# An audio tower layer on eight cores: new instruction orders, FFN in four one-row steps, one-pass layer norms, stores in two pieces, few idle matmuls

## The chip, the cores and the metric

The kernel runs on the 8 cores of one Trainium2 chip. Each core takes 4 of the 32 sequences ("rows" below) and no data passes between cores. The time is that of the slowest core, in microseconds (us) on the device. Engines: TensorE (PE, matmuls; PEld are its weight loads), VectorE (DVE), ScalarE (ACT), GpSimd (POOL); SyncE (SP) issues most DMAs.

## The reference

Per sequence x is 250x128. A sum over e is over 8 experts; only the structure that is computed is kept.

```python
h = conv1d(sign(x), sign(kernel), taps=3, VALID)          # 248 x 64
h = (h + bias - moving_mean) * rsqrt(moving_var + 1e-3) + beta
u = layernorm(layernorm(h)) * ln1_g + ln1_b
q, k, v = split(u @ qkv_w + qkv_b)
p = softmax(q @ k.T + rel_bias) * scale                    # 248 x 248, bias_table[m - n]
h = h + layernorm((p @ v) @ proj_w + proj_b) * ln2_g + ln2_b
xn = layernorm(h)
gate = top2(xn @ Wg.T + bg); w = softmax(gate)             # 2 of 8 experts
h = h + sum_e combine[e] * (relu(xn @ W1[e].T + b1[e]) @ W2[e].T + b2[e])
```

All 8 experts are computed densely (hidden 256), weighted by combine, which is zero for six of them.

## The kernel before

There are no loops over data on the chip. Each engine has one list of small steps (Python functions that issue one to a few instructions), written out by hand at the end of its block, and the engines meet only in semaphores. What sets the time is therefore the order of these lists.

**Tiling.** The 248 positions of a sequence are two tiles of 124.
**FFN.** It runs in steps of rows, `STEP_ROWS = (1, 2, 1)`: three steps, the middle one with two rows in 496 columns. In a step `w1(n)` makes the n-th of 16 blocks of 128 hidden units (two matmuls, with w_hi and w_lo), `relu(n)` on ACT or DVE copies it from its bank into a tile hid, and `w2(m)` (`w2_last` for the last pair of experts) multiplies it with W2: two experts side by side, 64 output columns each, and two blocks k of hidden units for each pair. The hid tiles are shared by all steps, so `relu` also waits for the second layer of the step before (`wait_step_before`). `gate(s)` to `combine(s)` find the two experts, `comb_T(s)` transposes the weights, ACT copies them (cT), and SP's `combine_out(s)` writes them to DRAM (c_dram) and reads them back four times as broadcasts over 64 partitions (cbc). `weigh(i)` on DVE needs a pair's product y and cbc and gives prod; POOL adds pairs (`add_products`, `add_last`); `out_all`, or `out_first` and `out_last` for the last row, transpose and add the sum back on PE; `finish` adds the residual; `store` writes.

**Banks.** `BANKS` (L47) lists for each of PE's 8 output banks which products use it and in what order. `free(name)` (L309) makes PE wait until the bank's product before has been copied out, and then issues `warm` idle matmuls of 256 columns (L307, `keep_busy`), which compute nothing that is used.

**Loads.** SP issues chan (batch norm and attention weights), the four rows of x one by one, rowp (row parameters, broadcast to 128 partitions), w1 (1 MB in two loads on one semaphore) and w2; ACT issues part (parameters by partition) and the two pieces of the Hankel table, 112 and 12 rows. `w1_high(c)` on ACT rounds an eighth of w1 and `w1_low(c)` on POOL makes the rest of it.

The start of ACT's list, as written:

```python
inv_rows_out(); qkv_weights_out(); attn_weights_out(); centre_in(0); centre_in(1); z_T_out(0)
centre_in(2); w1_high(0); keys_out(0); centre_in(3); values_out(0); z_T_out(1); w1_high(1); exps(0)
```

## Time and profile before

| what | value |
|---|---|
| median of 3 runs | 77.45 us (76.98 to 77.49) |
| the profiled execution, its own time | 77.43 us |
| its span (first to last instruction, slowest core, core 0) | 75.2 us |
| spans of the 8 cores | 73.1 to 75.2 us |
| busy: PE, DVE, ACT, POOL | 68.5, 46.0, 35.4, 24.4 us |
| PE matmul instructions, of them idle ones | 507, 128 |
| HBM read, written | 4.70 MB, 0.29 MB |

The profile is one execution on the slowest core; all positions are microseconds from the span's start. Busy time of PE holds the idle matmuls as well. Matmuls are pipelined: the start of the next one says more than the modelled end of one. Line numbers are those of the listing; where a helper issues (ACT's copies from a bank are all L529), the names tell the step. In the profile buffer numbers are left out, so w_hi is any piece of w1_hi, hid any hidden tile, cbc any step's broadcast weights; a releaser in brackets is what the idle time before an instruction ended with.

### The profile page before, as it was taken

What the parts mean: (1) busy time and instruction counts of PE and PEld (TensorE: products, weight loads), DVE (VectorE), ACT (ScalarE), POOL (GpSimd) and SP (SyncE); (2) the same over time, 40 slices, a digit from 0 to 9 for tenths busy, and PEclk for the clock granted to TensorE, in tenths of its full rate; (3) what the DMA queues carried; (4) which work ended last, traced back from release to release, by engine and by line L of the source; (5) the groups of instructions that cost most, each with busy time, mean ns of one, the idle gap of its engine ahead of it and who ended that gap; (6) DMA issues with size and microseconds to landing.
All of it is one profiled execution on the core that took longest, in us unless ns stands there. A gap on an engine that the chain in (4) does not pass through costs nothing.

```text
span 75.2 us, 1683 instructions; the slowest of 8 cores (73.1 to 75.2 us)
## 1 busy us (share of the span) xinstructions
PE 68.5 (91%) x507; PEld 51.9 (69%) x507; DVE 46.0 (61%) x230; ACT 35.4 (47%) x100; POOL 24.4 (32%) x41
## 2 busy tenths in 40 slices
PE   5995999992999999999999999999999999999900
PEld 4783778871888889889777797544873369965900
DVE  4207731960232677999998499967546378965510
ACT  0701014344688689448937499921593006930000
POOL 2120008592600377763433030030510478003300
PEclk9999999999999999999999999999999999999999
DMA  1895498951000000000000004413890154100021
GB/s 10 215 194 122 91 230 209 211 102 44 0 4 0 0 4 9 0 0 0 0 0 0 0 17 108 130 41 98 227 207 13 51 151 88 22 0 0 1 60 40
DMA packets 4253, 5.08 MB, mean 68 GB/s; under 512 B 1497, under 2 KB 3990, under 8 KB 4118
## 3 DMA queue, kind: packets, MB, share of 16 engines
q1 hardware_dynamic: 3950, 4.59, 26.9%
q10 hardware_dynamic: 296, 0.40, 2.0%
q8 instruction: 4, 0.07, 0.5%
q14 instruction: 3, 0.02, 0.1%
HBM read 4.70 MB, written 0.29 MB: 66 GB/s over the span
## 4 chain that ended last, share of the span: by engine, by line
PE 70%; DMA 18%; SPq 4%; ACT 1%; issue 1%; DVE 0%
PE bank L452 19%; DMA w_raw<-in_w1T 18%; PE bank L438 11%; PE bank L439 10%; PE bank L307 9%; PE bank L379 4%; PE bank L397 4%; PE bank L386 2%; SPq L268 2%; PE bank L481 2%; PE bank L364 2%; PE bank L371 2%; PE bank L407 1%; PE bank L417 1%; SPq L291 1%
## 5 line engine op out<-in xcount | busy, mean ns | idle before, releaser
L307 PE MATMUL bank<-const-bfloat16-1.0 128*128 128x256 bf16 x128 | 22.1, 289 | 2.1 <-ACT kk L529 1.4
L595 ACT ACTIVATE hid<-bank,part 128x248 f32<-128x248 f32 (+1 forms) x32 | 15.9, 538 | 8.2 <-PE bank L439 7.8
L307 PEld LDWEIGHTS bank<-const-bfloat16-1.0 128*128 128x128 bf16 x128 | 12.2, 106 | 6.6 <-ACT kk L529 1.6
L452 PE MATMUL bank<-hid,w_sb 128*64 128x248 f32 (+1 forms) x104 | 15.2, 428 | 0.0
L438 PE MATMUL bank<-xT,w_hi 128*128 128x256 f32 (+1 forms) x48 | 14.6, 330 | 0.0
L439 PE MATMUL bank<-xT,w_lo 128*128 128x256 f32 (+1 forms) x48 | 14.0, 316 | 0.0
L620 POOL TENSOR_TENSOR rstd<-vin,half 124x2 f32<-124x2 f32 x12 | 8.3, 704 | 10.8 <-DVE vin L763 8.4
L452 PEld LDWEIGHTS bank<-hid,w_sb 128*64 128x64 f32 x104 | 6.6, 136 | 6.4 <-issue 3.0
L438 PEld LDWEIGHTS bank<-xT,w_hi 128*128 128x128 f32 x48 | 9.0, 188 | 1.2 <-issue 0.4
L898 DVE TENSOR_SCALAR hid<-bank,part 128x248 f32<-128x248 f32 (+1 forms) x16 | 8.7, 553 | 1.1 <-PE bank L439 1.0
L439 PEld LDWEIGHTS bank<-xT,w_lo 128*128 128x128 f32 x48 | 9.0, 188 | 0.4
L635 POOL TENSOR_TENSOR w_lo<-w_raw,w_hi 128x256 fp32r<-128x256 f32 x8 | 5.8, 732 | 6.5 <-ACT w_hi L547 6.5
L907 DVE SCALAR_TENSOR_TENSOR prod<-bank,part,cbc 128x248 f32<-128x248 f32 (+1 forms) x9 | 4.9, 558 | 4.4 <-PE bank L452 3.5
L649 POOL TENSOR_TENSOR acc<-prod 128x248 f32<-128x248 f32 (+1 forms) x3 | 2.7, 886 | 13.6 <-DVE prod L907 13.6
L785 DVE CUSTOM_DVE_ANT_0 s_sb<-bank,hankel 124x248 f32<-124x248 f32 x8 | 3.3, 410 | 5.5 <-PE bank L379 5.5
L379 PE MATMUL bank<-kk,zT 65*124 65x248 f32 x16 | 4.7, 371 | 0.0
L630 POOL TENSOR_TENSOR hb<-h,rowp 124x128 f32<-124x128 f32 x4 | 1.9, 466 | 7.7 <-DMA rowp<-in_by_row 7.3
L571 ACT ACTIVATE prob<-s_sb,smin 124x248 f32<-124x248 f32 x8 | 4.0, 499 | 0.8 <-DVE smin L785 0.7
L649 POOL TENSOR_TENSOR acc<-acc,prod 128x248 f32<-128x248 f32 (+1 forms) x3 | 2.7, 895 | 4.1 <-DVE prod L907 4.1
L547 ACT ACTIVATE w_hi<-w_raw 128x256 fp32r<-128x256 f32 x8 | 3.1, 408 | 1.9 <-DMA w_raw<-in_w1T 1.9
L397 PE MATMUL bank<-v,pT 124*124 124x64 f32 x32 | 3.9, 265 | 0.0
L529 ACT ACTIVATE pT<-bank 124x248 f32<-124x248 f32 x8 | 3.0, 379 | 1.7 <-PE bank L386 1.7
(103 smaller groups left out, 97.5 us busy)
## 6 DMA issues: line engine op xcount, KB each, us to landing
w_raw<-in_w1T SPq DMA_DIRECT2D x2, 512.0 KB, 12.2
cbc<-c_dram SPq DMA_DIRECT2D x8, 124.0 KB, 3.6
cbc<-c_dram SPq DMA_DIRECT2D x4, 248.0 KB, 5.0
w_sb<-in_w2T SPq DMA_DIRECT2D x1, 512.0 KB, 14.1
x_in<-in_x SPq DMA_DIRECT2D x4, 125.0 KB, 5.4
out<-o SPq DMA_DIRECT2D x4, 62.0 KB
part<-in_by_part ACTq DMA_DIRECT2D x1, 206.0 KB, 2.7
hankel<-in_table_rev ACTq DMA_DIRECT2D x1, 162.8 KB, 5.0
```

The source lines that it names most:

```text
L307: nc.tensor.matmul(ps[:, 0:256], idle[:, 0:128], idle, start=True, stop=True)
L379: fills(nc.tensor.matmul(ps[0:T, 0:SEQ], zT[:, b, j * T:(j + 1) * T], kk[b][:], start=True, stop=True), f"s{i}")
L397: last = nc.tensor.matmul(ps[0:T, j * C:(j + 1) * C], pT[b][:, k, j * T:(j + 1) * T], v[b][:, k, :], start=(k == 0), stop=(k == NJ - 1))
L438: nc.tensor.matmul(ps[:, 0:NW[s]], w1_hi[:, col:col + 128], xT[s][:], start=True, stop=False)
L439: fills(nc.tensor.matmul(ps[:, 0:NW[s]], w1_lo[:, col:col + 128], xT[s][:], start=False, stop=True), f"w1_{n}")
L452: last = nc.tensor.matmul(ps[C * e2:C * e2 + C, 0:cols.stop - cols.start], w2_sb[:, 2 * pair + e2, k, :], hid[2 * slot + e2][:, cols], sta ...
L595: drains(nc.scalar.activation(hid[2 * slot + e2][:, 0:N[s]], product(f"w1_{n}")[:, 0:N[s]], ACT.Relu, bias=b1_sb[:, 2 * expert + k:2 * exp ...
L620: nc.gpsimd.tensor_tensor(rstd[i][b][:], vin[i][b][:], half[:, 0:NJ], ALU.pow).then_inc(s_pow[i], 1)
L635: nc.gpsimd.tensor_tensor(w1_lo[:, cols], w1_raw[:, cols], w1_hi[:, cols].bitcast(F32), ALU.subtract).then_inc(s_w1l, 1)
L649: nc.gpsimd.tensor_tensor(acc[i][:], one[:], other[:], ALU.add).then_inc(s_acc, 1)
L898: drains(nc.vector.tensor_scalar(hid[2 * slot + e2][:, 0:N[s]], product(f"w1_{n}")[:, 0:N[s]], b1_sb[:, 2 * expert + k:2 * expert + k + 1] ...
L907: drains(nc.vector.scalar_tensor_tensor(prod[i][:], product(f"y{i}")[:, 0:N[s]], b2_sb[:, pair:pair + 1], cbc[s][:, pair, :], ALU.add, ALU ...
```

## The change

**Orders and banks.** All five lists and the bank table are new. On ACT the first `w1_high` comes after the first two exponentials and on POOL the first `power` before the residuals. PE takes the w1 products of a step out of sequence and mixes those of different rows; w2 takes a whole pair of experts (both k) at a time.

**FFN.** Four steps of one row each. Every step has hid tiles of its own, so `wait_step_before` goes. 64 w1 products of 248 (computed as 256) columns instead of 32 of 248 and 16 of 496, four gate and combine steps instead of three, each with a DRAM write and four broadcasts of 124 KB. The steps' broadcasts are issued in the order 0, 1, 3, 2.

**Layer norms.** The input norm's subtraction moves from ACT into one DVE instruction per tile that subtracts and multiplies; the FFN norm does the same into xn (the buffer of y2), and `x_high` and `x_low` become a cast and a subtraction over both tiles.

**Loads and stores.** Rows 1 to 3 of x in one load on one semaphore; w1 in two column halves with a semaphore each; rowp moves from SP to ACT behind the Hankel table; every store in two pieces of 112 and 12 rows.

**Idle matmuls.** 26 at the start, 3 before `attn_weights`, 6 before `conv(1)`: 35 instead of 128.

```diff
-STEP_ROWS = (1, 2, 1)
+STEP_ROWS = (1, 1, 1, 1)
+W1_LOADS = 2
-    "pT7 cT0 cT1 out3".split(),
+    "xT2 w1_38 w1_33 w1_52 w1_48 w1_19 y8 w1_54".split(),
...
+        xn = y2
-        hid = [sb(f"hid{i}", [128, max(N)]) for i in range(2 * SLOTS)]
+        hid = [sb(f"hid{i}", [128, N[i // (2 * SLOTS)]]) for i in range(STEPS * 2 * SLOTS)]
...
-                sp.dma_start(out_rows[b], o_sb[b][:]).then_inc(s_out, 16)
+                sp.dma_start(out_rows[b][0:HANKEL_ROWS], o_sb[b][0:HANKEL_ROWS]).then_inc(s_out, 16)
+                sp.dma_start(out_rows[b][HANKEL_ROWS:T], o_sb[b][HANKEL_ROWS:T]).then_inc(s_out, 16)
...
-            for b in range(NB):
-                load_x(b)
-            sp.dma_start(rowp[:], by_row_in.partition_broadcast(128)).then_inc(s_row, 16)
-            for lo in (0, C):
-                sp.dma_start(w1_raw[lo:lo + C, :], w1T).then_inc(s_w1, 16)
+            sp.dma_start(x_in[:, 0, :], x[:, 0, :]).then_inc(s_x0, 16)
+            sp.dma_start(x_in[:, 1:NB, :], x[:, 1:NB, :]).then_inc(s_x, 16)
+            for i in range(W1_LOADS):
+                cols = slice(i * E * HID // W1_LOADS, (i + 1) * E * HID // W1_LOADS)
+                for lo in (0, C):
+                    sp.dma_start(w1_raw[lo:lo + C, cols], w1T[:, cols]).then_inc(s_w1[i], 16)
             sp.dma_start(w2_sb[:], w2T).then_inc(s_w2, 16)
-            for s in range(STEPS):
-                combine_out(s)
-            for b in range(NB):
-                store(b)
+            combine_out(0); combine_out(1); combine_out(3); combine_out(2); store(0); store(1); store(3); store(2)
...
+            act.dma_start(rowp[:], by_row_in.partition_broadcast(128)).then_inc(s_row, 16)
-                act.wait_ge(s_w1, 32)
+                act.wait_ge(s_w1[c * W1_LOADS // W1_CHUNKS], 32)
...
-                wait_step_before(dve, s, slot)
-                drains(nc.vector.tensor_scalar(hid[2 * slot + e2][:, 0:N[s]], product(f"w1_{n}")[:, 0:N[s]],
+                drains(nc.vector.tensor_scalar(hid[n][:], product(f"w1_{n}")[:, 0:N[s]],
...
+            def normalise(i, b, dst):
+
+                dve.wait_ge(s_ag[i], b + 1)
+                dve.wait_ge(s_pow[i], b + 1)
+                for j in range(NJ):
+                    mean, inv_dev = moment(i, b, j)
+                    last = nc.vector.tensor_scalar(dst[:, j, :], ln_source(i, b)[:, j, :], mean, inv_dev,
+                                                   ALU.subtract, ALU.mult)
+                return last
```

ACT before, from the combined attention weights (kkW, vW) to the copy of row 0's keys (kk0); centred are the subtractions of the first layer norm, w1_hi a piece of the rounded w1:

```order
L539 ACTIVATE kkW<-bank7 65x65
L541 ACTIVATE vW<-bank7,rowp 65x64
L555 ACTIVATE centred0_0<-h0,mv0_0 124x64 x2
L555 ACTIVATE centred0_1<-h1,mv0_1 124x64 x2
L529 ACTIVATE zT<-bank7 64x248
L555 ACTIVATE centred0_2<-h2,mv0_2 124x64 x2
L547 ACTIVATE w1_hi<-w1_raw 128x256
L529 ACTIVATE kk0<-bank6 65x248
```

ACT after, the same place and on to the first piece of w1_hi (prob are the exponentials, pT the transposed ones):

```order
L524 ACTIVATE kkW<-bank0 65x65
L526 ACTIVATE vW<-bank0,rowp 65x64
L514 ACTIVATE zT<-bank0 64x248
L514 ACTIVATE kk0<-bank0 65x248
L514 ACTIVATE v0<-bank3 124x128
L514 ACTIVATE zT<-bank1 64x248
L546 ACTIVATE prob0,rsum0<-s_sb0,smin0 124x248
L514 ACTIVATE kk1<-bank1 65x248
L546 ACTIVATE prob1,rsum0<-s_sb1,smin1 124x248
L514 ACTIVATE pT0<-bank2 124x2x124
L514 ACTIVATE v1<-bank0 124x128
L532 ACTIVATE w1_hi<-w1_raw 128x256
```

The piece of w1_hi has moved from ahead of the keys' copy to behind the first two exponentials, the copy of pT0 and the values of row 1.

SP before, from the first write of combine weights (cT to c_dram) with its broadcasts (cbc) to the first store:

```order
L273 DMA c_dram0<-cT0 16x124
L279 DMA cbc0<-c_dram0 64x2x248 x4
L273 DMA c_dram1<-cT1 32x124
L279 DMA cbc1<-c_dram1 64x2x496 x4
L273 DMA c_dram2<-cT2 16x124
L279 DMA cbc2<-c_dram2 64x2x248 x4
L284 DMA out<-o0 124x2x64
```

SP after, from the same place:

```order
L265 DMA c_dram0<-cT0 16x124
L271 DMA cbc0<-c_dram0 64x2x248 x4
L265 DMA c_dram1<-cT1 16x124
L271 DMA cbc1<-c_dram1 64x2x248 x4
L265 DMA c_dram3<-cT3 16x124
L271 DMA cbc3<-c_dram3 64x2x248 x4
L265 DMA c_dram2<-cT2 16x124
L271 DMA cbc2<-c_dram2 64x2x248 x4
```

There is one write more, all are of one row, and step 3 goes ahead of step 2.

PE before, in the last step, from the last two w1 products to the first pair of experts in the second layer (hid0 to hid3 give y8):

```order
L438 MATMUL bank3<-xT2,w1_hi 128x256
L439 MATMUL bank3<-xT2,w1_lo 128x256
L452 MATMUL bank6<-hid0,w2_sb 64x248
L452 MATMUL bank6<-hid1,w2_sb 64x248
L452 MATMUL bank6<-hid2,w2_sb 64x248
L452 MATMUL bank6<-hid3,w2_sb 64x248
```

PE after, near the end of the list: y9 (hid36 to hid39) and then the last three w1 products, w1_54, w1_30 and w1_46, and the last pair of row 0 (`w2_last(0)`, of whose four rows one is shown):

```order
L442 MATMUL bank4<-hid36,w2_sb 64x248
L442 MATMUL bank4<-hid37,w2_sb 64x248
L442 MATMUL bank4<-hid38,w2_sb 64x248
L442 MATMUL bank4<-hid39,w2_sb 64x248
L429 MATMUL bank7<-xT3,w1_hi 128x256
L430 MATMUL bank7<-xT3,w1_lo 128x256
L429 MATMUL bank3<-xT1,w1_hi 128x256
L430 MATMUL bank3<-xT1,w1_lo 128x256
L429 MATMUL bank6<-xT2,w1_hi 128x256
L430 MATMUL bank6<-xT2,w1_lo 128x256
L442 MATMUL bank0<-hid12,w2_sb 64x248
```

The first of these w1 products takes bank 7, which y8 of step 2 used before it; the bank table's line in the diff shows that order. On DVE the weighing of y8 stands behind those of y6 and y12.

## Rows read from the trace of the kernel before

**Rows 1.** The page, 40 equal slices: granted TensorE clock in tenths.
```profile
PEclk9999999999999999999999999999999999999999
```

**Rows 2.** The chain that ended last, whole span, share by line.
```profile
by line: PE bank L452 19.4%; DMA w_raw<-in_w1T 18.2%; PE bank L438 10.8%; PE bank L439 9.8%; PE bank L307 8.8%; PE bank L379 4.5%; PE bank L397 4.3%; PE bank L386 2.3%; SPq L268 2.2%; PE bank L481 2.1%; PE bank L364 1.7%; PE bank L371 1.5%;
```

**Rows 3.** The same chain in order of time: start us, us, what.
```profile
4.28 13.69 DMA w_raw<-in_w1T
```

**Rows 4.** PE by time: start us, us, operation, [idle before <-releaser].
```profile
0.78 5.06 PE L307 MATMUL bank<-const-bfloat16-1.0 128*128 128x256 bf16 x32 [0.78 <-PEq L990]
...
7.50 0.47 PE L344 MATMUL bank<-kq,xs 128*124 128x64 bf16 x6
...
18.73 0.39 PE L307 MATMUL bank<-const-bfloat16-1.0 128*128 128x256 bf16 x2 [1.37 <-ACT kk L529]
18.96 0.58 PE L379 MATMUL bank<-kk,zT 65*124 65x248 f32 x2
...
34.99 0.37 PE L438 MATMUL bank<-xT,w_hi 128*128 128x256 f32 x1
...
62.31 0.28 PE L439 MATMUL bank<-xT,w_lo 128*128 128x256 f32 x1
...
65.81 0.28 PE L439 MATMUL bank<-xT,w_lo 128*128 128x256 f32 x1
66.02 3.60 PE L452 MATMUL bank<-hid,w_sb 128*64 128x248 f32 x32
69.55 1.08 PE L481 MATMUL bank<-part,total 128*124 128x64 f32 x8
...
70.90 0.60 PE L491 MATMUL bank<-part,prod 128*124 128x64 f32 x4
```

**Rows 5.** DVE by time, the first stage.
```profile
6.06 0.29 DVE L722 TENSOR_SCALAR xs<-x_in 128x250 bf16<-128x250 f32 x1 [2.32 <-DMA x_in<-in_x]
...
8.50 0.29 DVE L728 TENSOR_TENSOR h<-bank,inv_row 124x128 f32<-124x128 f32 x1 [0.35 <-PE bank L350]
...
13.58 0.43 DVE L775 TENSOR_TENSOR z<-centred,rstd 124x128 f32<-124x128 f32 x1
```

**Rows 6.** POOL by time, the first stage.
```profile
11.45 0.45 POOL L630 TENSOR_TENSOR hb<-h,rowp 124x128 f32<-124x128 f32 x1 [7.31 <-DMA rowp<-in_by_row]
```

**Rows 7.** ACT by time, first piece of w_hi and first exponential.
```profile
18.00 0.42 ACT L547 ACTIVATE w_hi<-w_raw 128x256 fp32r<-128x256 f32 x1 [1.95 <-DMA w_raw<-in_w1T]
...
20.60 0.50 ACT L571 ACTIVATE prob<-s_sb,smin 124x248 f32<-124x248 f32 x1 [0.72 <-DVE smin L785]
```

**Rows 8.** Busy us of each engine in three stretches, PEclk, DMA share, GB/s.
```profile
20.60:33.96 13.36, 13.36 (x111) 11.74 (x109) 8.87 (x45) 9.68 (x34) 6.41 (x10) 1.00 0.01 2
33.03:52.51 19.48, 19.48 (x136) 14.05 (x135) 16.95 (x117) 12.63 (x34) 4.37 (x7) 1.00 0.14 38
72.00:75.20 3.20, 0.00 (x0) 0.00 (x0) 0.00 (x0) 0.00 (x0) 0.00 (x0) 1.00 0.22 49
```

**Rows 9.** SP's queue by time, from the first combine write on.
```profile
42.40 0.34 SPq L273 DMA_DIRECT2D c_dram<-cT  x1
43.77 3.64 SPq L279 DMA_DIRECT2D cbc<-c_dram  x4
...
50.19 2.52 SPq L279 DMA_DIRECT2D cbc<-c_dram  x4
53.11 0.31 SPq L273 DMA_DIRECT2D c_dram<-cT  x1
57.95 2.52 SPq L279 DMA_DIRECT2D cbc<-c_dram  x4
```

**Rows 10.** DMA issues by line, KB each, median us from issue to landing.
```profile
cbc<-c_dram SPq DMA_DIRECT2D x8, 124.0 KB, 3.6
...
x_in<-in_x SPq DMA_DIRECT2D x4, 125.0 KB, 5.4
```

**Rows 11.** Who SP's queue waited for: us in total, times, longest.
```profile
SPq L78 <- DMA out<-o: 2.7, 1, 2.7
```

More of the change, by code:

```diff
@@ L136, in audio_tower @@
         rstd = [[sb(f"rstd{i}_{b}", [T, NJ]) for b in range(NB)] for i in range(3)]
-        centred = [[sb(f"centred{i}_{b}", [T, NJ, C]) for b in range(NB)] for i in range(3)]
         z = [sb(f"z{b}", [T, NJ, C]) for b in range(NB)]
@@ L172, in audio_tower @@
         drained = [sem(f"bank{b}_drained") for b in range(len(BANKS))]
-        s_x = [sem(f"x_loaded{b}") for b in range(NB)]
+        s_x0 = sem("first_x_row_loaded")
+        s_x = sem("other_x_rows_loaded")
         s_chan = sem("channel_parameters_loaded")
@@ L177, in audio_tower @@
         s_hank = [sem(f"hankel_loaded{i}") for i in range(2)]
-        s_w1 = sem("w1_loaded")
+        s_w1 = [sem(f"w1_loaded{i}") for i in range(W1_LOADS)]
         s_w2 = sem("w2_loaded")
@@ L197, in audio_tower @@
         s_pow = [sem(f"ln{i}_rstd_ready") for i in range(3)]
-        s_ctr = [sem(f"ln{i}_centred") for i in range(3)]
+        s_xn = sem("xn_ready")
         s_hb = sem("hb_ready")
@@ L248, in row_columns @@
             return slice(first, first + SEQ)
-        def wait_step_before(eng, s, slot):
-            if s > 0 and slot // 2 < PAIRS - 1:
-                wait_filled(eng, f"y{PAIRS * (s - 1) + slot // 2}")
-            elif s > 0:
-                for b in ROWS_OF[s - 1]:
-                    wait_filled(eng, f"last{b}")
         def moment(i, b, j):
@@ L506, in _ @@
-            values(2, warm=2); prob_T(3, warm=2); scores(4, warm=2); scores(5, warm=2); attend(1, warm=2)
-            keys(3, warm=2); values(3, warm=2); prob_T(4, warm=2); prob_T(5, warm=2); scores(6, warm=2)
-            scores(7, warm=2); x_T(0); attend(2, warm=2); gate(0); prob_T(6, warm=2); w1(0); w1(1); prob_T(7, warm=2)
-            w1(2); w1(3); w1(4); w2(0); attend(3, warm=2); x_T(1); w2(1); w1(5); w1(6); w1(7); w1(8); w1(9); w2(2)
-            x_T(2); comb_T(0); w2(3); gate(1); w1(10); w1(11); w1(12); w1(13); w1(14); w1(15); w1(16); w1(17); w1(18)
@@ L516, in _ @@
-            out_first(3); out_last(3)
+            qkv_weights(); attn_weights(warm=3); inv_rows(); conv(0); shift(0); conv(1, warm=6); shift(1); conv(2)
+            conv(3); z_T(0); shift(3); shift(2); keys(0); values(0); z_T(1); scores(0); scores(1); keys(1)
+            values(1); z_T(2); prob_T(0); scores(3); prob_T(1); z_T(3); scores(2); attend(0); keys(2); keys(3)
+            prob_T(2); values(2); scores(4); scores(6); scores(7); values(3); scores(5); prob_T(3); prob_T(4)
+            attend(1); prob_T(5); prob_T(6); x_T(0); prob_T(7); attend(2); w1(14); w1(7); w1(8); gate(0); attend(3)
@@ new lines, in _ @@
+            w1(5); w1(4); w1(0); w1(3); w1(1); w1(6); w1(9); w1(10); w1(12); w1(2); w1(15); w1(13); w1(11); x_T(1)
+            w2(0); w2(2); w1(29); gate(1); comb_T(0); w1(16); w1(31); w1(28); w1(17); w1(27); w1(22); w1(21); w1(23)
+            w1(26); w1(18); x_T(2); w2(1); w1(38); w1(41); w1(39); x_T(3); w1(35); w1(33); gate(2); w1(32); w1(49)
+            w1(58); w1(63); w1(52); w1(57); w1(56); gate(3); w1(50); w1(55); w1(40); w1(48); w1(44); comb_T(1)
+            w1(51); w1(34); w1(61); w1(47); w1(36); w1(25); w1(19); w1(37); w1(20); w1(42); w2(12); comb_T(3)
@@ L946, in _ @@
[L946 to L949 removed]
+            bn_variance(); bn_bias_less_mean(); ln_matrix(); gate_weights(); bn_diagonals(); sign(0); kernel_signs()
```

189 lines of the change are left out of this document (81 added, 108 removed).

## The prediction

> **What bounds it now.** I read the page first. TensorE (PE) is the busiest engine in every part, at its full granted clock (2.4 GHz, 1.00) in all 40 slices [rows 1], but a quarter of its matmuls are idle ones, so I went on to the chain that ended last. It runs through PE for nearly all of its later part, and idle matmuls (L307) are 8.8% of it, 6.6 us of 75.2 [rows 2]. Its first quarter is a load: w1, issued at 4.28, lands 13.69 us later [rows 3], and only then does ScalarE (ACT) make the first piece of w_hi, at 18.00 [rows 7]. The time lines then give three stretches: the start, to the first score matmul at 18.96; attention, to the first matmul of the FFN at 34.99; the FFN and the output sums, to 71.50, the end of the matmuls that begin at 70.90 [rows 4]. After these come the last addition, store and landing, 3.7 us to the end of the span.
>
> **What the sum starts from.** The profiled execution took 77.43 us, a span of 75.2 and 2.2 around it; the median of the runs shown is 77.45, so no correction is due. Each term below is a difference to it. About 1% (0.8 us) is what a measurement of this kernel can tell from no change.
>
> **The start: 18.96 becomes 12.9, -6.1 us.** Three waits go.
> First, ACT sat idle for 1.95 us ahead of the w1 piece, which took another 0.3 before the copy of row 0's keys behind it could go [rows 7]. After the change keys, values, the next transpose and the first two exponentials stand ahead of the piece. PE itself waited 1.37 us for that copy [rows 4].
> Second, z of row 0. The sign of row 0 starts at 6.06 in both [rows 5]. Then 0.45 for two signs, and 1.0 from the conv's first matmul to h (7.50 to 8.50) [rows 4, 5]: h at 7.5. Statistics take 0.3. The next instruction of VectorE (DVE) now waits for three rows in one load. Single rows landed some 5.4 us after an issue [rows 10], the last of them issued near 2.6; I take 8.3, between 7.0 and 9.1. Moments and variance end at 8.9. The power on GpSimd (POOL) stood behind a residual that waited 7.31 us for the row parameters and ended at 11.9 [rows 6]; now the power is first and ends at 9.6. The subtraction no longer goes through ACT: two DVE instructions make z by 10.1, where it was made from 13.58 to 14.01 [rows 5]. That is 3.9 us.
> Third, idle matmuls between z and scores, which go with the first wait. From z at 10.1, transposition and copy 0.85, keys and copy 1.1: 12.05. The transposition of row 1 stands ahead of the score and its z needs a power of its own, which makes it 12.4, and I allow 0.5 for latencies between engines: 12.9. Bounds: 12.0, if the three rows land early, and 14.5, if they, or the row parameters that are now third on ACT's queue, come late.
>
> **Attention: 16.0 becomes 13.5, -2.5 us.** PE loses the idle pairs (23 between first score and x_T(0), two matmuls in 0.23 us, 5.2 in all) [rows 4], but ACT then sets the pace. From the first exponential at 20.60 [rows 7] to the end of xT of row 0 it worked 9.68 of 13.36 us [rows 8]. Between the same two ends it now has 1.8 us more: two exponentials with their sums at 0.6, a copy of pT and a piece of w_hi at 0.3. The first exponential should come 1.6 us after the first score as before; 1.6 and 11.5 give 13.1 for xT, against 15.0. The first w1 matmul also waits for a copy of pT in its bank: 13.5. The ends are 13.1 and the 16.0 of before.
>
> **The FFN's matmuls, -1.1 us.** PE ran without a pause from 34.99 to 71.50: 36.5 us. Fifteen w1 outputs took 3.50 us (62.31 to 65.81), so one is 0.233 and 64 are 14.9; one of two rows cost two of these. A row's second layer takes 3.53 (66.02 to 69.55), so four 14.1, and each of some 8 starts behind other work 0.13: 15.1. Output sums 2.5, and transpositions, gates, the last attention and combine 2.9 [rows 4]. Sum 35.4.
> **What feeds them, +0.9.** From x_T(0) to the last combine transposition DVE ran 117 instructions in 16.95 of 19.48 us, 0.145 each, and ACT 34, 0.37 each [rows 8]. The same part of the new order has 138 on DVE and 54 on ACT: by these means 20.0 us on both, beside 20.6 us of matmuls. Shorter layer norms are in this count, and the fourth gate step and the relus of single rows, which is why it grows. Three nearly full engines in fixed orders hold each other up: between 0 and +3 us; I take 0.9.
>
> **The combine weights, +5.9 us: a new wait.** Each step's weights go to DRAM and come back in four broadcasts, all on SP's queue. Write to first broadcast is 1.37 us on an empty queue (42.40 to 43.77) and four issues take 2.52, but the last write, issued right behind broadcasts, held SP for 4.84 us (53.11 to 57.95) [rows 9]. Those were four of 248 KB. With 124 KB the fourth lands about 3.6 after its own issue [rows 10], so a write behind it should take 3.1 from the end of the issues. Steps 1, 3 and 2 now follow each other: 1.4 + 2.5 + 3.1 + 2.5 + 3.1, then 3.7 until the first two broadcasts of step 2 have landed and 0.45 for weigh(8): 16.75 us after the copy of cT1.
> PE comes sooner. The copy of cT1 stands on ACT behind gate_exp(3), about 2.5 us ahead of comb_T(3); from there to w1(54) PE has 7 pairs of experts in the second layer, 7 w1 and 2 small transpositions, 8.4 us. w1(54) takes bank 7 after y8, so it waits for weigh(8): 16.75 - 10.9 = 5.9 us. Queued behind it are three w1, five pairs of experts and all output sums, 7.7 us of PE, and DVE's and POOL's last sums wait for those. Ends: 0, and +7 if each write waits as long as the one of before.
>
> **The end, -0.7 us.** With nothing but a store of 124 rows in flight the DMA share is 0.22 [rows 8], as if a few of the 16 engines worked, and the last store takes 2.7 us to land [rows 11]. In pieces of 112 and 12 rows I expect 1.0 less for the landing and 0.3 more for an issue. Ends: +0.3 and -1.3.
> The Trainium skill (DMA: Bandwidth & Descriptors, "Rules for kernel authors") says not to split a transfer over disjoint groups of partitions, since the pieces share the same engines and serialize. By that rule this term would be +0.3 and the sum 74.8; the share of 0.22 is why I do not follow it.
>
> Sum: 77.4 - 6.1 - 2.5 - 1.1 + 0.9 + 5.9 - 0.7 = 73.8 us.
>
> **Idle matmuls as a cover.** Of 128, 35 stay. The 32 at the start took 5.06 us, 0.158 each, against 0.115 at 18.73 [rows 4]: 1.4 us more than at speed, though the slice shows 1.00 there. The 1.37 us of idleness ahead of 18.73 left the clock at 1.00 [rows 1, 4]. By that nearest row I put the clock at 0; the other end is +1.4 in the new wait.
> The Trainium skill (TensorE: Matmul & The Clock Gate, "HAM oscillation — how this bites in real kernels") says that waits between bursts of matmuls bring the array back to half its clock. By that rule the wait before w1(54) alone would make the sum 75.2, and rival C follows from it too.
>
> **The rivals.**
> A, the forecast, 73.8.
> B, step 2's weights come in time, or half so. For it: a write on an empty queue takes only 1.37 us, 1.7 less for each of the two behind broadcasts, and PE may come later by waits of its own. With half the wait 70.9, with none 67.9.
> C, slower: the granted clock falls to half (1.2 GHz) in attention. PE has 8.9 us of real matmuls there (14.1 to x_T(0) less 5.2 of idle ones). At half clock 17.8, against 12.0 by which x_T(0) is due otherwise: +5.8, 79.6. It costs from the point where a third of that work runs at half, and the kernel is slower than before from three quarters on. Against it: every slice at 1.00. For it: nearly all of this cover goes, and the first 32 ran slowly.
> D, the fixed orders hold each other more: attention stays at 16.0 (+2.5) and the three-row load comes 0.8 later: 77.1, no change. For it: DVE was at 87% of the middle stretch already [rows 8].
>
> **Chances.** A 0.42, B 0.25, C 0.15, D 0.18. Faster: 0.40 of A, all of B, 0.09 of D, together 0.74. No change: 0.02 of A and 0.08 of D, 0.10. Slower: C and 0.01 of D, 0.16. The range runs from 69.0 (the lowest part of B left out) to 78.8 (most of C left out).
>
> **What would show it.** First score near 12.9; z of row 0 near 10.1; no wait of ACT for w1 ahead of the keys. First w1 matmul some 13.5 us after the first score, ACT nearly full in between. SP's queue: the writes of steps 1, 3 and 2 about 5.6 us apart. PE idle for 4 to 6 us before a w1 matmul that DVE's prod releases, some 8 us before PE's end. The last store landing in under 2 us. Wrong would be: a granted clock under 1.00 between 13 and 30 us, no idle PE in the last 20 us, or a first score after 14.5.

## The result, and the profile after

The changed kernel takes 93.8 us (median of 4 executions, 93.1 to 96.5) where the kernel before takes 77.5 on the same chip: a ratio of 1.210, 95% interval 1.199 to 1.221. It is 16.3 us slower. I had forecast 73.8 with a range to 78.8, and gave "slower" 0.16. In some executions of any of these kernels, the one before included (82.8 us in one of its four here), cores of a die show a lower clock and the time is longer; the ratios with an interval leave such executions out, the medians do not.

The profiled execution took 93.25 us, a span of 91.4. The page first: its busy times, and TensorE's granted clock in 40 slices of 2.3 us.

```profile
PE 78.9 (86%) x471; PEld 63.0 (69%) x471; DVE 46.5 (51%) x251; ACT 37.5 (41%) x109; POOL 24.8 (27%) x43
PE   6978799999999999999999999999993403999930
PEclk9999955555555555555599999999999955558996
```

Against [rows 1], 1.00 throughout, the clock is at half (1.2 GHz) in 15 slices after the start and in four near the end. TensorE is busy all the same: at half clock a sparse engine looks full. The stretches of the slowest core, with us, PE busy (instructions), clock, DMA share and GB/s:

```profile
12.50:37.20 24.70, 24.55 (x96) 0.50 0.14 32
37.20:45.40 8.20, 8.20 (x40) 0.50 0.01 2
45.40:70.00 24.60, 23.89 (x192) 1.00 0.22 54
70.00:76.80 6.80, 1.06 (x8) 0.72 0.36 111
76.80:83.00 6.20, 6.17 (x28) 0.50 0.01 4
```

PE by time, the same core (start, us, operation, idle before it and its releaser), beside [rows 4]:

```profile
12.49 0.61 PE L348 MATMUL bank<-part,z 124*64 124x124 f32 x2
14.16 1.09 PE L355 MATMUL bank<-zT,kkW 65*65 65x248 f32 x2
...
16.19 1.86 PE L370 MATMUL bank<-kk,zT 65*124 65x248 f32 x4
...
34.84 0.67 PE L398 MATMUL bank<-id_r,xhl 124*128 124x124 f32 x2
...
37.25 0.56 PE L429 MATMUL bank<-xT,w_hi 128*128 128x256 f32 x1
...
45.77 0.28 PE L429 MATMUL bank<-xT,w_hi 128*128 128x256 f32 x1
45.89 0.28 PE L430 MATMUL bank<-xT,w_lo 128*128 128x256 f32 x1
...
71.27 1.06 PE L442 MATMUL bank<-hid,w_sb 128*64 128x248 f32 x8 [1.87 <-DVE prod L879]
76.83 0.58 PE L429 MATMUL bank<-xT,w_hi 128*128 128x256 f32 x1 [4.50 <-DVE prod L879]
...
78.41 5.90 PE L442 MATMUL bank<-hid,w_sb 128*64 128x248 f32 x32
...
87.15 0.60 PE L468 MATMUL bank<-part,total 128*124 128x64 f32 x4
```

Cut where the prediction cuts, the two spans differ by:

| stretch | before | after | difference | forecast |
|---|---|---|---|---|
| start, to the first score | 18.96 | 16.19 | -2.8 | -6.1 |
| attention, to the first w1 | 16.03 | 21.06 | +5.0 | -2.5 |
| FFN and sums, to the end of the matmuls | 36.5 | 50.5 | +14.0 | +5.7 |
| last addition, store, landing | 3.7 | 3.7 | 0.0 | -0.7 |

The third row can be split. The two waits are 1.87 and 4.50, 6.4 in all. The 8.2 us from 37.2 to 45.4 ran at half clock; e1 below does the same instructions at full clock in 4.5: +3.7. The 32 matmuls at 78.41 took 5.90 us against 3.60 for as many in [rows 4], and three w1 outputs 1.58 against 0.72 behind 45.4: +3.2. What is left is 37.2, against the forecast's 35.4 and 0.9: +0.9.

SP's queue shows the chain that the new wait hangs on, as foreseen from [rows 9]: the first broadcast follows the write by 3.9 and 3.1 us where other broadcasts are under way, and by 1.4 where none are (2.2 for the first step's, from 49.27 to 51.47).

```profile
59.09 0.33 SPq L265 DMA_DIRECT2D c_dram<-cT  x1
60.49 2.48 SPq L271 DMA_DIRECT2D cbc<-c_dram  x4
63.01 0.57 SPq L265 DMA_DIRECT2D c_dram<-cT  x1
66.92 2.48 SPq L271 DMA_DIRECT2D cbc<-c_dram  x4
69.44 0.57 SPq L265 DMA_DIRECT2D c_dram<-cT  x1
72.49 2.48 SPq L271 DMA_DIRECT2D cbc<-c_dram  x4
```

### The profile page after: what moved, and what is told of

It reads as the page before. It is cut to its first block, busy times and chain, and to the rows that moved or that the text cites. A ratio compares the mean times of both kernels' runs of the same rounds, so it can differ in the third digit from the quotient of the medians.

```text
span 91.4 us, 1658 instructions; the slowest of 8 cores (86.3 to 91.4 us)
## 1 busy us (share of the span) xinstructions
PE 78.9 (86%) x471; PEld 63.0 (69%) x471; DVE 46.5 (51%) x251; ACT 37.5 (41%) x109; POOL 24.8 (27%) x43
## 4 chain that ended last, share of the span: by engine, by line
PE 58%; DMA 22%; SPq 7%; ACT 6%; issue 1%; DVE 1%
PE bank L442 11%; DMA x_in<-in_x 9%; DMA c_dram<-cT 9%; PE bank L370 7%; PE bank L388 7%; PE bank L429 7%; PE bank L430 6%; SPq L271 6%; ACT hid L569 5%; PE bank L355 4%; DMA cbc<-c_dram 3%; PE bank L377 3%; PE bank L362 3%; PE bank L335 2%; PE bank L348 2%; PE bank L341 2%
## 5 line engine op out<-in xcount | busy, mean ns | idle before, releaser
L569 ACT ACTIVATE hid<-bank,part 128x248 f32<-128x248 f32 x47 | 19.7, 466 | 20.2 <-PE bank L430 20.1
L429 PE MATMUL bank<-xT,w_hi 128*128 128x256 f32 x64 | 20.4, 343 | 4.5 <-DVE prod L879 4.5
L442 PE MATMUL bank<-hid,w_sb 128*64 128x248 f32 x128 | 17.7, 424 | 1.9 <-DVE prod L879 1.9
L429 PEld LDWEIGHTS bank<-xT,w_hi 128*128 128x128 f32 x64 | 14.6, 228 | 6.7 <-DVE prod L879 4.9
L430 PE MATMUL bank<-xT,w_lo 128*128 128x256 f32 x64 | 18.8, 316 | 0.0
L430 PEld LDWEIGHTS bank<-xT,w_lo 128*128 128x128 f32 x64 | 14.6, 228 | 0.0
L870 DVE TENSOR_SCALAR hid<-bank,part 128x248 f32<-128x248 f32 x17 | 7.9, 472 | 7.3 <-PE bank L430 7.2
L298 PE MATMUL bank<-const-bfloat16-1.0 128*128 128x256 bf16 x35 | 6.3, 350 | 1.7 <-PEq L964 0.8
L388 PEld LDWEIGHTS bank<-v,pT 124*124 124x124 f32 x32 | 7.2, 326 | 0.7 <-ACT pT L514 0.5
L298 PEld LDWEIGHTS bank<-const-bfloat16-1.0 128*128 128x128 bf16 x35 | 4.2, 126 | 3.3 <-issue 0.7
```

The costliest lines, as they stand in the source:

```text
L298: nc.tensor.matmul(ps[:, 0:256], idle[:, 0:128], idle, start=True, stop=True)
L388: last = nc.tensor.matmul(ps[0:T, j * C:(j + 1) * C], pT[b][:, k, j * T:(j + 1) * T], v[b][:, k, :], start=(k == 0), stop=(k == NJ - 1))
L429: nc.tensor.matmul(ps[:, 0:NW[s]], w1_hi[:, col:col + 128], xT[s][:], start=True, stop=False)
L430: fills(nc.tensor.matmul(ps[:, 0:NW[s]], w1_lo[:, col:col + 128], xT[s][:], start=False, stop=True), f"w1_{n}")
L442: last = nc.tensor.matmul(ps[C * e2:C * e2 + C, 0:cols.stop - cols.start], w2_sb[:, 2 * pair + e2, k, :], hid[2 * (SLOTS * s + slot) + e2] ...
L569: drains(nc.scalar.activation(hid[n][:], product(f"w1_{n}")[:, 0:N[s]], ACT.Relu, bias=b1_sb[:, 2 * expert + k:2 * expert + k + 1]), f"w1_ ...
```

## The experiments

Theory 1: the loss is mainly TensorE's granted clock, which fell because the idle matmuls that covered the gaps were taken out; the new wait ahead of w1(54) is a second loss. Theory 2: the new orders and the steps of one row hold the engines up, whatever the clock. The base e1 is the changed kernel with the idle matmuls put back. First score, attention and clock below are those of the slowest core of the profiled execution, and the range of all executions stands behind the median. The first score differs from core to core of one execution (15.1 to 17.9 in the changed kernel, 16.9 to 19.0 in the one before), so a difference under some 1 us in that column says nothing; attention is alike on cores with the same clock, to 0.1 us.

| run | median us (range) | first score | attention | clock at half |
|---|---|---|---|---|
| before | 77.5 (77.0 to 77.5, one 82.8) | 18.96 | 16.0 | nowhere |
| after | 93.8 (93.1 to 96.5) | 16.19 | 21.1 | 12 to 46 us, and behind the wait |
| e1 all idle back | 88.2 (87.4 to 88.4) | 18.18 | 16.5 | 68 to 77 us, behind the wait |
| e2 idle in the start | 92.3 (91.4 to 94.5) | 16.98 | 19.8 | 19 to 43 us, behind the wait |
| e3 idle in attention | 93.4 (92.4 to 96.1) | 21.24 | 20.8 | 10 to 30 us, behind the wait |
| e4 before, few idle | 86.4 (83.7 to 86.5) | 16.95 | 20.5 | 15 to 50 us |
| e5 writes on ACT | 84.65 (84.4 to 85.7) | 18.59 | 16.5 | behind the wait, shorter |
| e6 one idle a step | 87.1 (85.6 to 88.0) | 18.39 | 14.2 | behind the wait |
| e7 loads undone | 87.8 (87.4 to 89.6) | 17.29 | 16.5 | behind the wait |
| e8 order of the end | 85.0 (84.6 to 85.9) | 17.86 | 16.5 | last 3 us of matmuls |
| e9 combined, lighter cover | 97.5 (92.3 to 98.4) | 18.36 | 26.0 | 12 to 46 us, end |
| e10 after, end mended | 91.9 (91.8 to 92.1) | 17.50 | 21.1 | 10 to 47 us, last 6 us of matmuls |
| e11 as e9, one store | 97.6 (92.8 to 97.8) | 18.30 | 24.7 | 11 to 42 us, end |
| e12 idle in the wait | 87.0 (86.3 to 87.5) | 17.39 | 16.5 | 66 to 72 us |
| e13 end mended, light | 84.45 (84.1 to 84.8) | 18.65 | 16.5 | last 2 us of matmuls |
| e14 before, w1 later | 77.2 (76.9 to 77.6, one 84.9) | 18.18 | 16.0 | nowhere |
| e15 e1, one store | 88.4 (87.6 to 91.5) | 17.80 | 16.5 | behind the wait |
| e16 after, loads undone | 92.6 (92.3 to 92.7) | 16.12 | 21.1 | 10 to 44 us, behind the wait |
| e17 e14, one idle a step | 75.15 (74.7 to 76.0) | 18.28 | 13.9 | nowhere |
| e18 e17, fewer ahead of keys | 75.1 (74.7 to 76.2) | 17.81 | 13.9 | nowhere |

### Which theory: e1 to e4

e1, e2 and e3 change TensorE's list of the changed kernel: both edits, the first alone, the second alone.

```diff
-            qkv_weights(); attn_weights(warm=3); inv_rows(); conv(0); shift(0); conv(1, warm=6); ...
+            qkv_weights(warm=4); attn_weights(warm=4); inv_rows(warm=4); conv(0, warm=4); ...
-            conv(3); z_T(0); shift(3); shift(2); keys(0); values(0); z_T(1); scores(0); ...
+            conv(3, warm=4); z_T(0, warm=6); ... keys(0, warm=6); values(0, warm=2); z_T(1, warm=2); ...
```

> The changed kernel with the idle matmuls of the kernel before put back: 4 ahead of each weight product and conv, 6 ahead of z_T(0) and keys(0), 2 ahead of each later step up to attend(2). Theory 1 (the loss is TensorE's granted clock, at half because its cover is gone): the granted clock stays at 1.00 up to the FFN; first score near 14.8 us (16.19 less what matmuls between 12.5 and 16.2 cost at half clock), attention 14 to 15.5 us in place of 21.1, the w1 matmuls at some 0.24 us an output from the first on (3.6 us less up to 45.4); the new wait ahead of w1(54) stays, and the half clock behind it too. Sum about 82 us, between 79 and 84. Theory 2 (the new orders and steps of one row hold the engines up, whatever the clock): attention stays at 19 us or more, and the time at 89 us or more.

88.2, above its range. The clock held to the wait, and attention fell from 21.1 to 16.5 as expected. But the first score came 3.4 us later than forecast here: four idle matmuls ahead of each short step of the start stand on the path. TensorE was busy for the whole of attention (5.00 of each 5.00 us), so there the cover is work too. The time fits neither theory's range: idle matmuls give back 5.6 us net, and this run alone does not say how much of the rest is the clock.

> The changed kernel with 4 idle matmuls ahead of each weight product and each conv (the start alone), attention as changed. Theory 1: the clock holds to some 14 us and then falls to 0.50 in attention all the same, since the matmuls there are as sparse as before: 91 to 93.5 us. If a warm array once reached attention and stayed at full clock, so that only the start's idle matmuls mattered, the time would be as in the run with all of them, about 82. Theory 2: 92 to 94.

92.3. On seven of the eight cores the clock is at 1.00 at the first score and at half by 18 to 20 us, and attention takes 19.6 to 20.0 us; cover in the start does not carry over there. On core 4, whose first score is at 17.43, the clock held until 30 us:

```profile
core 0: 90.2 us, clock 0.811
core 4: 83.6 us, clock 0.907
```

Attention took 14.13 us on it (to 31.56), without one idle matmul there. Against 21.06 in the changed kernel, with the same matmuls, that is what the half clock costs in attention: 6.9 us.

> The changed kernel with idle matmuls from z_T(0) on (6, 6 and then 2 a step) and none added ahead. Theory 1: the clock may dip near 12.5 us and comes back; attention 14 to 17 us, 81 to 85 us in all. Theory 2: 89 us or more.

93.4, a miss. All six executions took 92.4 us or more. In the profiled one the clock fell at 10 to 12 us on four cores, before the cover began, and on three of these stayed at half for some 17 to 20 us of matmuls without a gap (20.00 of 20 us busy on core 0). The other four held it up to the new wait. The spans of two cores say what that is worth with one and the same program:

```profile
core 0: 91.5 us, clock 0.832
core 2: 80.4 us, clock 0.977
```

e4 is the other way round, the kernel before with nothing but its cover taken out:

```diff
-            inv_rows(warm=4); conv(0, warm=4); ... z_T(0, warm=6)
-            keys(0, warm=6); values(0, warm=2); z_T(1, warm=2); ...
+            inv_rows(); conv(0); ... conv(1, warm=6); ... attn_weights(warm=3); ... z_T(0)
+            keys(0); values(0); z_T(1); ...
```

> The kernel before with its idle matmuls taken out as in the change (28 at the start stay, 3 ahead of attn_weights, 6 ahead of conv(1), none from conv(2) on); its orders and steps are untouched. Theory 1: the granted clock falls to 0.50 between z_T(0) and the FFN, attention grows from 16.0 us by 4 to 7 and the first FFN outputs run at half clock for some us: 84 to 90 us. Theory 2: the time stays within 2 us of the kernel before, 75.5 to 79.5.

86.4, 8.9 us slower by the medians and 6.3 by its fastest execution (83.7), with orders, steps and loads of the kernel before. All eight cores of the profiled execution (84.8 us) were at half for 24 us or more, and attention took 20.4 to 20.5 us for 16.0. Its clock by slices:

```profile
PEclk9999999755555555555555559999999999999995
```

Theory 1 holds for the larger part. e9 and e11 below then gave the price directly.

### The end: e5, e8, e10, e12, e13

e5, on e1, moves a step's write off SP's queue:

```diff
-                wait_drained(sp, f"cT{s}")
-                sp.dma_start(c_dram[s]..., cT[s][:]).then_inc(s_cw[s], 16)
+                wait_drained(act, f"cT{s}")
+                act.dma_start(c_dram[s]..., cT[s][:]).then_inc(s_cw[s], 16)
```

> The changed kernel with the idle matmuls of e1_idle_all (88.2 us), and the write of each step's combine weights to DRAM issued on ScalarE's queue right behind the copy of cT, no longer on SP's queue behind the broadcasts. Theory 1 (the waits of the last 25 us come from the chain write, four broadcasts, write on SP's queue): the writes of steps 3 and 2 go out together near 56 us and land before SP is through with step 1's broadcasts; the last broadcasts are issued 3 to 5 us sooner, the waits ahead of y9 and w1(54) shrink from 6.7 to 2 or 3 us in all: 83.5 to 86. Rival (the DMA engines are what is shared, the queue's order does not matter): the writes take the longer to land by what they start earlier, 87 to 89.

84.65, 3.5 us faster than e1: the chain write, broadcast, write on one queue cost that much, as the prediction had it. The wait ahead of w1(54) went from 4.7 to 2.1 us; the one of y9 (2.5 after 2.1) did not.

e8, on e1, puts work that needs nothing of step 2 ahead of the wait. TensorE's list and the bank table are shown; the relus on ScalarE, the weighings on VectorE and the additions on GpSimd are reordered to match:

```diff
-    "xT2 w1_38 w1_33 w1_52 w1_48 w1_19 y8 w1_54".split(),
+    "xT2 w1_38 w1_33 w1_52 w1_48 w1_19 w1_54 y8".split(),
-            ... w1(24); w2(8); w2(6); ... w2(14); w2(10); w2(9); w1(54); w1(30); w1(46); w2_last(0); w2(13); ...
+            ... w1(24); w1(54); w2(6); ... w1(30); w1(46); w2(8); w2(14); w2(10); w2_last(0); w2(9); w2(13); ...
```

> As e1_idle_all (88.2 us), with the order of the last 20 us mended: w1(54) takes its bank ahead of y8, so that the last w1, the last pairs of rows 0, 1 and 3 and the first output stand ahead of all that waits for step 2's combine weights, on TensorE, VectorE, GpSimd and ScalarE. Theory 1 (the order put independent work behind the wait for the last broadcast): the broadcasts land as in e1 near 70.5, but only some 9 to 11 us of work are behind it in place of 15: 82 to 85 us. Rival (the work behind the broadcast is short of DVE or GpSimd and not moved by the order): 87 to 89.

85.0, within the range: no wait over 2.0 us is left on TensorE.

e10 is the changed kernel with these two edits and no cover.

> The changed kernel with its own few idle matmuls and loads, the combine writes on ScalarE's queue and the mended order of the end: only the new wait is taken away. By theory 1 the two losses add: the wait (6.4 us) and the half clock behind it (some 3) go, the half clock of attention and the first FFN outputs stays: 85 to 88 us from 93.8. If TensorE's lateness at half clock already hides the broadcasts, 90 or more.

91.9: only 1.9 us back, where theory 1's sum had 6 to 9. From the first w1 to the last 32 second-layer matmuls it is 4.3 us shorter than the changed kernel (38.56 to 75.47, against 37.25 to 78.41), but from there to TensorE's last instruction it takes 11.0 us in place of 8.7, as e8 does: the order of this version puts step 2's sums behind all of row 0's and row 1's, TensorE waits for them (1.53 and 0.75 us), and from 81 us the clock is at half. So part of what came out of the wait went into the end; besides, this core's first w1 came 1.3 us later, which the edits, all of them later in the lists, can't have done. e13 tries to mend this. It is e5 with w1(54), w1(30) and w1(46) moved ahead (the other engines' lists to match), step 2's sums placed between those of rows 0 and 1, and `free('y13', warm=24)` ahead of w2(9).

> As e1_idle_all (88.2 us), with the combine writes on ScalarE's queue (e5, 84.65), w1(54), w1(30) and w1(46) ahead of the wait, step 2's sums not behind those of rows 0 and 1 as they were in e8, and 24 idle matmuls ahead of w2(9). If wait, order and the clock behind the wait are three separate costs: 3.5 from the writes, some 2 from the order and 1 to 2 from the clock: 80.5 to 83 us, granted clock 1.00 to about 75 us. If the end is a chain of sums on VectorE, GpSimd and TensorE whatever stands where (e10 and e8 both took 12.0 us from their second-last block of second-layer matmuls to TensorE's end): 83.5 to 85.

84.45, as the rival had it, though no wait over 1.5 us is left and the clock holds to the last 4 us. PE and POOL at its end:

```profile
70.51 3.60 PE L440 MATMUL bank<-hid,w_sb 128*64 128x248 f32 x32
...
76.30 0.71 POOL L627 TENSOR_TENSOR acc<-acc,prod 128x248 f32<-128x248 f32 x1
77.15 0.62 PE L458 MATMUL bank<-part,acc 128*124 128x64 f32 x4 [1.48 <-POOL acc L627]
```

The last 32 second-layer matmuls run to 74, and then POOL's additions of 0.71 stand one behind the other up to the last row's sum at 77.0. From the start of those 32 to TensorE's last instruction it takes 8.1 us, with the clock at 1.00 nearly all the way, and e1 8.6 with the clock at half for the first four. In this order, then, the end is bound by the sums; e12 shows that it is another matter in the order of the changed kernel.

e12, on e1, fills the wait itself:

```diff
+            free('w1_30', warm=36);
             w1(54); w1(30); w1(46); w2_last(0); ...
```

> As e1_idle_all (88.2 us), with 36 idle matmuls (4.2 us at 0.115) ahead of the wait of w1(54), in a bank that is free. TensorE waits there for 4.7 us and then runs its next matmuls, some 6 us of them, at half clock. If the half clock is the price of that wait: the matmuls behind it run at 0.12 us again, the clock stays at 1.00 to the end, 84.5 to 86.5 us. If the matmuls behind it are held by the chain of sums on VectorE and GpSimd anyway: 87.5 to 88.7.

87.0, between the two ranges. On the profiled core the wait of y9 had grown (3.4 us), the clock was at half from 66 to 72 us, and the idle matmuls ran into that: w1(54) started 2.0 us after the product that it needs was ready. Behind them the clock was at 1.00:

```profile
74.74 3.60 PE L442 MATMUL bank<-hid,w_sb 128*64 128x248 f32 x32
...
81.18 0.60 PE L468 MATMUL bank<-part,total 128*124 128x64 f32 x4
```

From the last 32 second-layer matmuls to TensorE's last group this takes 6.44 us, here and on the other seven cores of the execution. In e1, with the same order, it took 7.15 to 8.64 us on the eight cores, and in the changed kernel 8.74 (78.41 to 87.15). So the half clock behind the wait does cost there, up to 2.3 us; the fill took part of that back by its own length (the median is 1.2 us below e1). On three of the eight cores the clock held to the end, with spans of 81.4 to 82.2 us; the five others took 83.4 to 85.2.

### Loads, cover and stores: e6, e7, e9, e11, e15, e16

e6 is e1 with `warm=1` in place of `warm=2` in attention.

> As e1_idle_all (88.2 us), with one idle matmul in place of two ahead of each attention step from values(0) to attend(2). In e1 TensorE has no gap in attention (16.5 us), so the idle matmuls themselves are on its path: 29 fewer at 0.115 us are 3.3 us. If the clock stays at 1.00 with half the cover: 85 to 87 us, attention 13.5 to 15. If one a step is too few to hold the granted clock: it falls to 0.50 in attention on some cores and the time is 91 to 94.

87.1. The clock held to the wait, and attention took 14.2 us on all eight cores, 2.3 less and no more than e2's core 4 took with no idle matmuls. By the medians 1.1 of it reached the time (its executions spread from 85.6 to 88.0).

e7 is e1 with the loads of the kernel before:

```diff
-            sp.dma_start(x_in[:, 0, :], x[:, 0, :]).then_inc(s_x0, 16)
-            sp.dma_start(x_in[:, 1:NB, :], x[:, 1:NB, :]).then_inc(s_x, 16)
+            for b in range(NB):
+                sp.dma_start(x_in[:, b, :], x[:, b, :]).then_inc(s_x[b], 16)
+            sp.dma_start(rowp[:], by_row_in.partition_broadcast(128)).then_inc(s_row, 16)
-            act.dma_start(rowp[:], by_row_in.partition_broadcast(128)).then_inc(s_row, 16)
```

> As e1_idle_all (88.2 us), with the loads of the kernel before: rows of x one by one, and the row parameters on SP's queue ahead of w1 in place of third on ScalarE's. My sum had the first score at 12.9; it came at 16.2 in the changed kernel, behind x row 0 (sign at 7.50 in place of 6.06) and the row parameters (in at 12.1, ScalarE waited 4.0 us for them). If the loads are the cause: sign of row 0 near 6.1, the first score 1.5 to 3 us sooner, 85 to 87 us. If they are hidden by the idle matmuls and the chain sign, conv, layer norm: within 0.7 of 88.2.

87.8, 0.4 below e1: hidden, by its second range. e16 is the same edit on the changed kernel alone.

> The changed kernel (93.8 us) with the loads of the kernel before (rows of x one by one, row parameters on SP's queue) and nothing else. If the loads made the first score late: sign of row 0 near 6.1, z of row 0 near 10.5, first score 13.5 to 15 in place of 16.19; the time falls by as much, 91.5 to 93, since attention stays at half clock. If the clock (half from 12.5 us on) makes it late: first score at 15.5 or more and 93 to 94.5 us.

92.6, 1.2 us faster, but the first score is at 16.12, and the median of the eight cores is 16.2 for 16.6: the loads are not what made it late by 3.3 us. On DVE and POOL (changed kernel) one sees what did:

```profile
10.04 0.29 DVE L697 TENSOR_SCALAR xs<-x_in 128x250 bf16<-128x250 f32 x1 [0.31 <-DMA x_in<-in_x]
10.25 0.24 DVE L725 BATCH_NORM_AGGREGATE mv<-bn 124x2 f32<-124x6 f32 x2
10.41 0.26 DVE L697 TENSOR_SCALAR xs<-x_in 128x250 bf16<-128x250 f32 x1
10.59 0.16 DVE L738 TENSOR_SCALAR vin<-mv 124x2 f32<-124x2 f32 x1
10.82 0.72 POOL L595 TENSOR_TENSOR rstd<-vin,half 124x2 f32<-124x2 f32 x1 [6.05 <-DVE vin L738]
```

The signs of rows 1 and 2 stand between row 0's statistics and its variance. Where the 1.2 us came from I can't say: on the slowest cores of the profiled executions the first scores differ by 0.07.

e9 puts together e7's loads, e5, e8, `warm=2` in the start (z_T(0) and keys(0) too) and `warm=1` in attention.

> The changed kernel with what helped so far together: loads of the kernel before, 2 idle matmuls ahead of each step of the start, 1 ahead of each attention step, the combine writes on ScalarE's queue, and the mended order of the end. From e1 (88.2): lighter cover of attention 1.1 by e6's median to 2.3, loads 0.4, lighter start 1 to 2, writes 3.5, order 3.2, the last two overlapping by about half: 79 to 82 us, slower than the kernel before by 2 to 5. If two idle matmuls a step are too few in the start, the clock falls to 0.50 from 10 or 12 us on and the time is 84 to 88.

97.5 us. The second case came, and dearer than its range of 84 to 88. Its six executions run from 92.3 to 98.4, the changed kernel's four from 93.1 to 96.5, so it is no faster than the change itself; that it is slower can't be said. It differs from e6, which held the clock, in the start's cover and in loads, writes and order, so that the thin cover of the start let the clock fall is likely, not shown. e11 is e9 with one store per row; the eight cores of its profiled execution (92.8 us) ran one program with three histories of the clock, and show the price best.

> As e9_combined, with each row stored in one piece of 124 rows as in the kernel before. My term for the two pieces was -0.7 (landing 1.0 sooner, an issue more at 0.3). In the changed kernel the last matmul stands 3.8 us ahead of the end of the span, as in the kernel before (3.7). If the pieces are worth nothing: within 0.5 us of e9; if the landing gains nothing and the issues cost, 0.5 to 1.5 us faster than e9, since the last three rows' six issues stand one behind the other; by my term 0.7 slower.

Core 0 and core 5 of one execution, 13 to 27 and 27 to 40 us:

```profile
core 0 of [0, 1, 2, 3, 4, 5, 6, 7], span 79.5 us
...
13.00:27.00 14.00, 13.79 (x106) 1.00 0.17 37
27.00:40.00 13.00, 12.40 (x101) 1.00 0.00 1
```
```profile
core 5 of [0, 1, 2, 3, 4, 5, 6, 7], span 91.0 us
...
13.00:27.00 14.00, 14.00 (x58) 0.50 0.17 38
27.00:40.00 13.00, 13.00 (x54) 0.50 0.00 1
```

Attention took 14.2 us on core 0 (16.37 to 30.54), 24.7 on core 5 (18.30 to 42.98), and 17.8 on core 1, whose clock came back at 27. The same instructions in one execution, 11.5 us apart in span: with e2's core 4 and e4 that settles theory 1 for the larger part of the loss, without the cost of extra cover.

e15 is e1 with one store for each row.

> As e1_idle_all (88.2 us), with each row stored in one piece. If the two pieces cost (six issues one behind the other at the end, 0.95 us for each row in place of some 0.4): 87.0 to 87.9. By my term of -0.7 for the pieces: 88.6 to 89.2. Within 0.4 of 88.2 if landing and issue cancel.

88.4 against 88.2: two pieces gain nothing that this run can tell (e9 against e11, 97.5 to 97.6, says no more).

### A faster version: e14, e17, e18

```diff
-            centre_in(2); w1_high(0); keys_out(0); centre_in(3); values_out(0); z_T_out(1); w1_high(1); exps(0)
+            centre_in(2); keys_out(0); centre_in(3); values_out(0); z_T_out(1); w1_high(0); w1_high(1); exps(0)
```

> The kernel before with one move: on ScalarE the first piece of w_hi stands behind the copies of row 0's keys and values and of z_T(1), no longer ahead of the keys. My first term of the start: TensorE's 1.37 us of waiting ahead of the keys' copy goes. If that wait was on the path: 75.7 to 76.8 us (77.5 less 0.8 to 1.7), faster than both kernels. If GpSimd's w_lo or the exponentials are late in its place: 77 to 78.

77.2, ratio 0.995 (0.992 to 0.998): in the second range. TensorE's wait for the copy is gone and the first score 0.8 us sooner on the profiled core (0.2 by the median of eight), but the last matmul starts at 71.07, not before [rows 4]'s 70.90. Of this, the forecast's first wait, little was on the path.

e17 adds `warm=1` for `warm=2` in attention; e18 also `warm=3` for `warm=6` ahead of z_T(0) and keys(0).

> e14_before_w1_later (77.2 us) with one idle matmul in place of two ahead of each attention step (27 fewer, 0.115 us each, 3.1 us of TensorE's time). If the clock holds as in e6: attention 14 to 15 in place of 16.0, 75.0 to 76.5 us, faster than both kernels. If ScalarE and VectorE are the pace of attention and not TensorE: 76.7 to 77.4. If the clock falls on some cores: 80 to 86.

> As e17, and 3 idle matmuls in place of 6 ahead of z_T(0) and of keys(0) (0.7 us less ahead of the first score). If the clock holds: 0.3 to 0.8 us below e17, 74.4 to 76. If that is where the cover is thin, as in e9: it falls on some cores to 0.50 from some 13 to 16 us on, and the time is 80 to 87, with cores of one execution 5 us and more apart.

75.15, ratio 0.974 (0.967 to 0.980), and 75.1, ratio 0.968 (0.962 to 0.974). Both beat both kernels; between them there is no difference to be told. The clock of e17's profiled core is at 1.00 in all slices, and attention 13.9 us:

```profile
18.28 0.58 PE L379 MATMUL bank<-kk,zT 65*124 65x248 f32 x2
...
32.15 0.37 PE L438 MATMUL bank<-xT,w_hi 128*128 128x256 f32 x1
```

Twenty-seven idle matmuls of 0.115 us are 3.1 us; 2.1 came through.

## Why the prediction was wrong

**The step that failed: "By that nearest row I put the clock at 0".** The row was TensorE's 1.37 us of idleness ahead of 18.73, after which the clock stayed at 1.00 [rows 1, 4]. But that gap lay between stretches of back to back matmuls, idle ones included, and the change removed just these. e4 shows the cost of the removal alone: 6 to 9 us. A gap by itself says little: in the changed kernel TensorE's longest gap between 6 us and the fall of the clock at 12 us was 0.48 us.

**Rival C was the mechanism, and its price was short by some 9 us.** It had the place (attention), the level (half) and the sign. Its 8.9 us of matmuls "at half clock 17.8" gave an attention of 19.3; it took 21.1. The 2.4 us from x_T(0) to the first w1 were 1.5 in it, left at full clock, and up to x_T(0) it took 18.65 for 17.8, of which some 0.4 is prob_T(6), which the new order puts ahead of x_T(0). Its larger fault is where it stops: the half clock went on for 8.2 us into the FFN (+3.7) and came again behind the new wait (+3.2, where the working had +1.4 as the far end). I gave it 0.15 with "every slice at 1.00" against it, though those slices were of a kernel that had the cover.

The rule cited beside it, the Trainium skill's "TensorE: Matmul & The Clock Gate", section "HAM oscillation — how this bites in real kernels", is borne out behind the new wait: 0.50 after 4.50 us. In the start the clock fell with no wait of that kind ahead of it.

**The start, -2.8 for -6.1: mis-sized.** Of the 3.3 us, x row 0 came 1.4 later on this core (sign at 7.50, not 6.06; 5.75 to 7.50 over the eight), the chain to z took 0.7 more (z ended at 12.24, forecast 10.1), and z to the first score 3.95 for 2.8, at half clock (3.2 on core 2, which was at full clock there, so some 0.7 of it is the clock). The loads were not it (e16), and the wait for w1 was worth some 0.4 us in the kernel before (e14, 0.5% of 77.5), not the 1.37 that TensorE stood still.

**Attention, -2.5: not reached.** ScalarE did not become its pace; TensorE at half clock did. At full clock with one idle matmul a step it takes 13.9 to 14.2 us (e6, e11's core 0, e17), and 14.1 with none (e2's core 4), so the 13.5 forecast was near what the engines can do.

**The FFN, -1.1 and +0.9: near,** 37.2 for 36.3 once waits and half clock are taken off.

**The new wait, +5.9: right in place, releaser and size** (6.4, in two parts, of which I had named only the second). What it is worth if removed is another matter: with the writes moved 3.5 us (e5), in the changed kernel's own state 1.9 (e10), in part because the end behind it grew by 2.3.

**The end, -0.7: wrong,** 0.0, and e15 finds nothing in the two pieces. The rule that I set aside (the Trainium skill, "DMA: Bandwidth & Descriptors", "Rules for kernel authors") would have had +0.3, which is nearer; 0.3 us is below what e15 can tell.

In sum: start +3.3, attention +7.6, half clock in the FFN +3.7 and +3.2, the new wait +0.5, the rest of the FFN +0.9, the end +0.7: 19.9 of the 20.0 by which 93.8 missed 73.8. Some 14.5 of it is the clock: 6.9 in attention (21.06 less e2's 14.13), 3.7, 3.2 and 0.7 of the start.

What stays open: how much of the 3.2 us behind the wait the time would gain if the clock held there without a fill (e12), what gave e16 its 1.2 us, and why cores with one program keep the clock or lose it.

## What to carry to other kernels

A clock row of 1.00 is a property of the kernel with its fillers; when a change removes them, price the clock as lost until an experiment says otherwise, and carry the price past the stretch where it falls, up to the row where it would come back. Look at all cores: one that kept the clock by luck shows the price without any edit. Fillers are also work: where TensorE has no gap they cost their full length, so the best count lies between, and is found by halving them on the chip, stage by stage and with all cores in view. A wait is worth what the path loses when it is gone, and an order that fills it can give the time back to a longer end: compare the stretch behind the wait as well as the wait.
